# First attention of a four-layer block: score matmuls all on 72 rows, value matmuls in fours, split parts stored by chunk

## The chip, the cores and the metric

The kernel runs on one core of a Trainium2 chip. The time is the device time of one execution in microseconds, as the median of a few runs; beside it there is one profiled execution, whose span runs from its first to its last instruction. TensorE multiplies, VectorE, ScalarE and GpSimd compute on vectors, SyncE only issues DMAs here. The five engines run each its own program in order and meet at semaphores.

## The reference

Eight sublayers change one tensor `x` of shape (4, 256, 128): four pairs of a cross-attention to `ctx_1024` (same shape) and a feed-forward. Each adds its output times the tanh of a gate. The change touches the first one:

```python
    q = jax.nn.relu(query @ Wq + bq)          # query: layer norm of x, 2 x 16 heads of 8 per token
    k = jax.nn.relu(key @ Wk + bk)            # key, value: ctx_1024
    v = jax.nn.relu(value @ Wv + bv)
    scores = jnp.einsum('bqhd,bkhd->bhqk', qh, kh) / jnp.sqrt(jnp.float32(D))
    scores = jnp.where(causal[None, None], scores, jnp.float32(NEG))
    probs = jax.nn.softmax(scores, axis=-1)
    out = jnp.einsum('bhqk,bkhd->bqhd', probs, vh).reshape(B, S, H * D)
    out = out + q
    return _layer_norm(out, gamma, beta)
```

There are 16 heads of 8 columns and 256 tokens in each of 4 batches. The sublayer behind it routes each token to 2 of 9 experts (softmax, top 2, silu-gated, 352 inner columns); the others are three more attentions and three more feed-forwards, one of them with ternary and one with 4-bit weights.

## The kernel before, in words

The 1024 tokens are two halves (`u` = 0 and 1) of 512 tokens, four tiles of 128. Each engine's program is written per half and sublayer as a generator with phases. `weave` calls the phases in the order of one long string, `ORDER`: "0" is the next phase of half 0, "1" of half 1, "t" and "f" preparations of weights on VectorE. All engines use the same string, so it sets the order of work on each. Each half has four PSUM banks.

**Start.** SyncE and ScalarE load weights and inputs. Rows of biases and of later parameters go one by one into `rows_in`, TensorE turns them into `colv` and ScalarE copies that; the key and query activations (relu with bias, lines 1233 and 1238) take their bias from it. GpSimd makes masks, identities, `pick` and zeros first; TensorE waits for all 12 constants before its first instruction.

**Split parts.** A query or key value is split into three bf16 parts. ScalarE and VectorE write them into `parts0`, and SyncE stores them in DRAM (`q_rows`, `k_rows`) repeated so that 9 x 8 = 72 rows (`SPLIT`) hold all products of parts. `load_chunk` brings four heads (`HC4`, a chunk `c` of four chunks) back as 72 rows into `k_chunk` and `q_chunk`, two chunks at a time in buffers.

**Slots.** `slots0` makes 56 slots per half. For each chunk the first pass ("scan", 6 slots) multiplies query parts by key parts (72 rows), adds the causal mask (`ident_b` with `causal_b`, 128 rows), and VectorE takes the row maximum from PSUM (line 1564). A "top" slot turns the maxima, as three bf16 parts for four heads = 12 rows, into `tops`. The second pass ("weigh", 6 slots) multiplies keys by queries (72 rows), then subtracts the maximum with a matmul of `pick` by `tops`, on 12 rows, head by head, adds the mask, and ScalarE takes the exponential (line 1254) into `exps`, which lies on the same memory as `parts0`. Slots 0, 1, 3, 4 of a pass have two heads with 256 columns each (slots 0 and 3 of the first pass and 2 and 5 of the second have four heads with 128). Two slots later `att_values` multiplies the exponentials by the values (9 columns, the ninth gives the sum), each head in its own group of 32 columns, f32 and hence two instructions each in the trace. An "out" slot ends the chunk: the sums are turned, VectorE divides (line 1577). A slot waits for what emptied its bank three slots earlier.

All matmuls go through the helper of line 684. In the trace `late` is `k_chunk`, `qm` is `q_chunk`, `w` (or `w14`) is `pick`, `big` (or `big2`) beside it is `tops`, `big` with `FC` is `exps` with the values, `w_big` and `w12n` are expert weights.

While half 0's last slots run, half 1 is one and a half chunks behind. Half 0 then goes on to the routed feed-forward: norms, logits, top 2, ranks, positions (`pos`, line 1647), GpSimd scatters the tokens to DRAM rows, SyncE loads them by expert, TensorE turns them (line 889).

## Time and profile before

| | us |
|---|---|
| median of 3 runs (lowest, highest) | 627.85 (624.0, 631.09) |
| the profiled execution | 626.69 |
| its span | 625.0 |
| TensorE busy in it | 493.8 |
| VectorE | 336.2 |
| ScalarE | 211.5 |
| GpSimd | 77.5 |
| mean granted clock of TensorE | 0.789 |

The page gives busy times by engine, the same in 40 slices with TensorE's granted clock, the DMA queues, the chain of work that ended last, the costliest groups of instructions and the DMA issues. A group's line names the line of the code, the engine, the operation, what it writes and reads with partitions x elements, its count, its sum and the mean of one. "Granted clock" 1.00 is 2.4 GHz and 0.50 is 1.2 GHz. Matmuls are pipelined: the distance from one start to the next tells their price better than the duration of one. PEld are the loads of the stationary operand.

### The profile page before, as it was taken

To read this page: it belongs to the slowest core of one execution; us is meant where nothing else is said; L and a number is where in the kernel's file an instruction comes from. 1 tells how busy PE (TensorE), PEld (TensorE's weight loads), DVE (VectorE), ACT (ScalarE), POOL (GpSimd) and SP (SyncE) were. 2 spreads that over 40 slices of the span, in tenths; PEclk is the share of its full clock that TensorE was granted. 3 is DMA by queue.
4 is the path that set the end of the run, shared out by engine and by line. 5 is a ranking of instruction groups with operands and counts; after the bars stand their busy time and mean duration, and the time that the engine had idled before them with its cause. 6 is when DMAs were issued, how large, how long until landed. Compare 5 with 4: busy or idle time off the path is not lost.

```text
span 625.0 us, 8428 instructions
## 1 busy us (share of the span) xinstructions
PE 493.8 (79%) x2949; PEld 351.4 (56%) x2949; DVE 336.2 (54%) x1119; ACT 211.5 (34%) x468; POOL 77.5 (12%) x104
## 2 busy tenths in 40 slices
PE   4589999999989789967779978687674664698791
PEld 2334333444437779966667866576463343577791
DVE  2744322433495635544456867668877966626111
ACT  2211212232124323313057356232631432065560
POOL 5000000000051230141310010000000001301122
PEclk9755555995556889988689999888886786588896
DMA  5796651410006056254721000000000000230632
GB/s 116 224 310 173 206 149 33 133 39 2 0 30 175 15 170 174 79 150 137 236 61 39 1 2 0 1 0 2 0 0 2 1 0 1 63 114 17 171 87 63
DMA packets 63099, 49.61 MB, mean 79 GB/s; under 512 B 5169, under 2 KB 58578, under 8 KB 63058
## 3 DMA queue, kind: packets, MB, share of 16 engines
q1 hardware_dynamic: 59890, 45.34, 25.2%
q0 software_dynamic: 1536, 3.15, 1.6%
q10 hardware_dynamic: 1632, 0.59, 0.4%
q8 instruction: 23, 0.38, 0.3%
q14 instruction: 18, 0.15, 0.1%
HBM read 36.61 MB, written 12.45 MB: 79 GB/s over the span
## 4 chain that ended last, share of the span: by engine, by line
PE 51%; DVE 23%; issue 8%; DMA 6%; POOL 5%; ACT 5%; SPq 1%; POOLq 0%; DVEq 0%
PE ps L684 46%; POOL rstd L623 2%; DVE XN L1446 2%; DVE st L1462 2%; DVE late L1441 2%; DMA big<-xs_rows 1%; DVE X L1715 1%; ACT big L1207 1%; PE ps L709 1%; DVE sc L1487 1%; DVE qm L1441 1%; PE ps L814 1%; DVE qm L1446 1%; POOL xs_rows L642 1%; DMA xs_rows<-XN,pos 1%
## 5 line engine op out<-in xcount | busy, mean ns | idle before, releaser
L623 POOL TENSOR_TENSOR rstd<-veps,neg_half 128x4 f32<-128x4 f32 x22 | 22.4, 1016 | 402.2 <-DVE veps L1445 348.8
L1564 DVE TENSOR_REDUCE sc<-ps 128x2 f32<-128x512 f32 (+1 forms) x48 | 32.6, 691 | 70.8 <-PE ps L684 70.8
L1254 ACT ACTIVATE big<-ps 128x512 f32<-128x512 f32 x48 | 28.6, 597 | 98.8 <-PE ps L684 98.8
L684 PE MATMUL ps<-qm,late 128*128 128x128 f32 (+2 forms) x224 | 54.8, 312 | 1.1 <-ACT big L1179 0.8
L684 PE MATMUL ps<-qm,w_big 128*128 128x128 f32 x344 | 46.6, 286 | 0.0
L684 PEld LDWEIGHTS ps<-qm,w_big 128*128 128x128 f32 x344 | 43.7, 202 | 0.6 <-issue 0.5
L684 PE MATMUL ps<-w2t,big 128*128 128x128 f32 x312 | 39.9, 282 | 2.0 <-ACT big L1304 1.2
L684 PEld LDWEIGHTS ps<-w2t,big 128*128 128x128 f32 x312 | 38.4, 197 | 5.1 <-ACT big L1304 2.7
L684 PE MATMUL ps<-big,FC 128*9 128x256 f32 (+2 forms) x272 | 40.5, 455 | 0.0
L684 PE MATMUL ps<-big,w 12*128 12x128 bf16 (+1 forms) x128 | 39.8, 311 | 0.0
L684 PEld LDWEIGHTS ps<-qm,late 72*128 72x128 bf16 (+1 forms) x224 | 27.2, 156 | 21.9 <-issue 12.7
L1441 DVE TENSOR_TENSOR big<-ps,big 128x384 f32<-128x384 f32 x32 | 17.6, 555 | 34.8 <-PE ps L684 34.8
L1179 ACT ACTIVATE big<-ps 128x512 f32<-128x512 f32 (+3 forms) x46 | 21.8, 497 | 40.6 <-PE ps L684 24.4
L684 PE MATMUL ps<-w_big,big 128*128 128x128 f32 x236 | 33.5, 284 | 2.2 <-ACT big L1179 1.6
L684 PEld LDWEIGHTS ps<-w_big,big 128*128 128x128 f32 x236 | 30.3, 199 | 3.1 <-ACT big L1179 2.4
L1283 ACT ACTIVATE big<-ps 128x384 f32<-128x384 f32 x32 | 15.7, 491 | 48.0 <-PE ps L684 47.8
L1304 ACT ACTIVATE big<-ps,w1s 128x512 f32<-128x512 f32 x36 | 23.2, 690 | 16.0 <-PE ps L684 16.0
L684 PE MATMUL ps<-late,qm 72*128 72x128 bf16 (+1 forms) x128 | 26.8, 333 | 1.8 <-DMA qm<-q_rows 1.8
L1715 DVE SCALAR_TENSOR_TENSOR X<-ps,cw,X 128x128 f32<-128x128 f32 x72 | 20.2, 343 | 14.0 <-PE ps L684 13.9
L1446 DVE TENSOR_SCALAR XN<-X,mv,rstd 128x128 f32<-128x128 f32 x64 | 17.8, 342 | 18.2 <-POOL rstd L623 18.2
L684 PEld LDWEIGHTS ps<-big,w 12*128 12x128 bf16 x128 | 12.3, 96 | 24.0 <-issue 16.8
L684 PE MATMUL ps<-x_parts,w1t 128*128 128x512 f32 x72 | 23.5, 441 | 1.0 <-ACT big L1304 1.0
(318 smaller groups left out, 942.2 us busy)
## 6 DMA issues: line engine op xcount, KB each, us to landing
w_big<-in_L_ffn_W SPq DMA_DIRECT2D x16, 256.0 KB, 6.6
big<-xs_rows SPq DMA_DIRECT2D x12, 256.0 KB, 3.3
ys_rows<-big SPq DMA_DIRECT2D x12, 256.0 KB, 2.5
k_rows<-big SPq DMA_DIRECT2D x6, 384.0 KB, 4.9
q_rows<-big SPq DMA_DIRECT2D x6, 384.0 KB, 5.6
late<-k_rows SPq DMA_DIRECT2D x8, 288.0 KB
qm<-q_rows SPq DMA_DIRECT2D x8, 288.0 KB
w12n<-in_L_ffn_W SPq DMA_DIRECT2D x9, 256.0 KB, 3.7
```

The lines of the kernel that those rows point to most:

```text
L623: nc.gpsimd.tensor_tensor(rstd[:, k, :], veps[:, k, :], neg_half[:, :], ALU.pow).then_inc(S("rstd"), 1)
L642: nc.gpsimd.indirect_dma_start(xs_rows[u], bass.IndirectOffsetOnAxis(ap=pos[:, u, HT * k + t:HT * k + t + 1], axis=0), XN[:, tok(t, u), :] ...
L684: return nc.tensor.matmul(o, l, r, start=start, stop=stop, **at)
L1179: return nc.scalar.activation(o, i, ACT.Copy)
L1254: nc.scalar.activation(exps(u, n), bank(u, k % 3), ACT.Exp, scale=ATT).then_inc(S(f"ex{u}"), 1)
L1283: nc.scalar.activation(gated(u, b), lanes(u, b, 0), ACT.Silu).then_inc(S(f"g_{u}"), 1)
L1304: nc.scalar.activation(hidden(u, s % 4), bank(u, s % 3), ACT.Silu, scale=w1s[:, 0, s:s + 1]).then_inc(S(f"h{u}"), 1)
L1441: return nc.vector.tensor_tensor(o, x, y, op)
L1446: return nc.vector.tensor_scalar(o, x, s1, s2, op0, op1)
L1462: last = nc.vector.bn_stats(st[:, u, t, :], z[:, t, :])
L1564: last = nc.vector.tensor_reduce(to, bank(u, k % 3).rearrange("p (h k) -> p h k", h=4 if g < 0 else 2), AX, ALU.max)
L1715: last = nc.vector.scalar_tensor_tensor(out=xt, in0=bk(u, 3)[:, t, :], scalar=cw[:, tok(t, u), n:n + 1], in1=xt, op0=ALU.mult, op1=ALU.add)
```

## The change

- **72 rows.** The `pick` matmuls take `SPLIT` = 72 rows instead of 12. GpSimd zeroes `tops` once, so the 60 further rows add nothing.
- **Values in fours.** `att_values` does nothing for slots 0 and 3; at slots 1 and 4 it does all four heads of both slots (256 columns each). Visits per half fall from 24 to 16.
- **By chunk.** `by_depth` orders the columns of the key and query weights by chunk, depth, head, so that a chunk's parts lie on 32 partitions. `q_rows` and `k_rows` get a chunk dimension. Each of the 6 stores of a half becomes four of 32 partitions (96 KB), spread over the phases; `load_chunk` waits for its chunk's stores. The first exponential of a half waits for all 24.
- **Biases.** The two bias rows are loaded alone, put in the new order by VectorE, turned by TensorE and copied by ScalarE (`bqk`); `colv` follows later, without them.
- **Start.** Wk, Wq and Wv are loaded on ScalarE's queue, the inputs first on SyncE's; projections stand in another order; GpSimd makes the constants needed at once first and the others behind two roots; TensorE waits for 1 constant, then 5, then 12.
- **Order.** `ORDER` is another string in all of its parts; expert weights of the second sublayer are loaded from slot 4 on instead of 0.

```diff
 ORDER = """
-0001011000000000100000000001101110010001000000111001110111000101100001001001101111101101100100001011
...
+0001011010000011110100101000000000111011000000010000011011011000100010000100101111101111000100001011
...
-        q_rows = [nc.dram_tensor(f"q_rows{u}", [3, 3, HD, HEADS, HC], BF16).ap() for u in range(2)]
-        k_rows = [nc.dram_tensor(f"k_rows{u}", [3, 3, HD, HEADS, HC], BF16).ap() for u in range(2)]
+        q_rows = [nc.dram_tensor(f"q_rows{u}", [CHUNKS, 3, 3, HD, HC4, HC], BF16).ap() for u in range(2)]
+        k_rows = [nc.dram_tensor(f"k_rows{u}", [CHUNKS, 3, 3, HD, HC4, HC], BF16).ap() for u in range(2)]
...
+        def by_chunk(w):
+
+            return w.rearrange("p (c h d) -> p c d h", c=CHUNKS, h=HC4), "p (c d h) -> p c d h"
...
+            def store_keys(u, c):
+                for i in range(3):
+                    sp.dma_start(k_rows[u][c, :, i].rearrange("j d h t -> (d h) j t"), parts0(u, 0)[32 * c:32 * (c + 1), :, :]).then_inc(S(f"stored{u}"), 16)
+
+            def store_queries(u, c):
+                for j in range(3):
+                    sp.dma_start(q_rows[u][c, j].rearrange("i d h t -> (d h) i t"), parts0(u, 1)[32 * c:32 * (c + 1), :, :]).then_inc(S(f"stored{u}"), 16)
 
             def load_chunk(u, c):
-                for dst, src in ((k_chunk(u, c), k_rows[u]), (q_chunk(u, c), q_rows[u])):
-                    sp.dma_start(dst[0:SPLIT, :, :], src.rearrange("j i d h t -> (j i d) h t")[:, HC4 * c:HC4 * (c + 1), :]).then_inc(S(f"ld{u}_{c % 2}"), 16)
+                sp.wait_ge(S(f"stored{u}"), 96 * (c + 1))
+                for dst, src in ((k_chunk(u, c), k_rows[u][c]), (q_chunk(u, c), q_rows[u][c])):
+                    sp.dma_start(dst[0:SPLIT, :, :], src.rearrange("j i d h t -> (j i d) h t")).then_inc(S(f"ld{u}_{c % 2}"), 16)
 
             def l0_attention(L, u):
                 yield
                 need(sp, "kp", u)
-                for i in range(3):
-                    sp.dma_start(k_rows[u][:, i].rearrange("j d h t -> (d h) j t"), parts0(u, 0)).then_inc(S(f"stored{u}"), 16)
+                store_keys(u, 0)
                 yield
                 need(sp, "qp", u)
-                for j in range(3):
-                    sp.dma_start(q_rows[u][j].rearrange("i d h t -> (d h) i t"), parts0(u, 1)).then_inc(S(f"stored{u}"), 16)
-                yield
-                sp.wait_ge(S(f"stored{u}"), 96)
+                store_queries(u, 0)
                 load_chunk(u, 0)
-                load_chunk(u, 1)
+                yield
+                store_keys(u, 1)
+                store_queries(u, 1)
                 yield
                 for k, (what, c, i) in enumerate(SLOTS0):
+                    if k == 0:
+                        load_chunk(u, 1)
+                    if k == 0 or k == 3:
+                        if k == 3:
+                            sp.wait_ge(S(f"stored{u}"), 96 * 3)
+                        store_keys(u, 2 + k // 3)
+                        store_queries(u, 2 + k // 3)
...
-            pe.wait_ge(S("const"), 12)
-            for u in range(2):
-                pe.wait_ge(S(f"ld_c{u}"), 16)
-                turn(u, 2, lambda t: C[:, tok(t, u), :], "ct_ps")
+            pe.wait_ge(S("const"), 1)
...
-                    mm(o[:, j, :], pick[0:3 * HC4, h, :], tops(u)[0:3 * HC4, q0:q0 + n], False, False)
+                    mm(o[:, j, :], pick[0:SPLIT, h, :], tops(u)[0:SPLIT, q0:q0 + n], False, False)
...
             def att_values(u, c, i):
 
+                if i % 3 == 0:
+                    return
                 pe.wait_ge(S(f"ex{u}"), 6 * c + i + 1)
...
-                b, g = i // 3, i % 3
-                t = 2 * b + g // 2
-                q0, n, heads = (256 * b + P, P, range(HC4)) if g == 2 else (256 * b, 2 * P, (2 * g, 2 * g + 1))
-                for j, h in enumerate(heads):
-                    last = mm(bank(u, 3)[32 * h:32 * h + HD + 1, q0:q0 + n], values0[:, tok(t, u), HC4 * c + h, :],
-                              exps(u, 6 * c + i)[:, n * j:n * (j + 1)], g < 2, g == 2, tile_position=(0, 32 * h))
-                last.then_inc(S(f"pv{u}"), 1)
+                b, last = i // 3, i % 3 == 2
+                t, q0, n = (2 * b + 1, 256 * b + P, P) if last else (2 * b, 256 * b, 2 * P)
+                for h in range(HC4):
+                    src = exps(u, 6 * c + i)[:, P * h:P * (h + 1)] if last else exps(u, 6 * c + i - 1 + h // 2)[:, n * (h % 2):n * (h % 2 + 1)]
+                    ins = mm(bank(u, 3)[32 * h:32 * h + HD + 1, q0:q0 + n], values0[:, tok(t, u), HC4 * c + h, :], src,
+                             not last, last, tile_position=(0, 32 * h))
+                ins.then_inc(S(f"pv{u}"), 1 if last else 2)
...
                         act.wait_ge(S(f"s_ps{u}"), k + 1)
+                        if n == 0:
+                            act.wait_ge(S(f"stored{u}"), 96 * CHUNKS)
...
```

TensorE's order shows the values in fours. Before, from the end of a four-head slot of the second pass to the next value visit (`causal_t` closes a slot, `big,FC` are values, two or four heads):

```order
L684 MATMUL ps<-causal_t,ident_b 128x512
L684 MATMUL ps<-big,FC 9x256 x2
L684 MATMUL ps<-late,qm 128x256 x2
L684 MATMUL ps<-causal_b,ident_b 128x2x128
L684 MATMUL ps<-qm,late 128x256
L684 MATMUL ps<-big,w 128x256
L684 MATMUL ps<-qm,late 128x256
L684 MATMUL ps<-big,w 128x256
L684 MATMUL ps<-causal_t,ident_b 128x2x128
L684 MATMUL ps<-big,FC 9x128 x4
```

After the change, the same place of the program:

```order
L714 MATMUL ps<-causal_t,ident_b 128x512
L714 MATMUL ps<-big,FC 9x256 x4
L714 MATMUL ps<-late,qm 128x256 x2
L714 MATMUL ps<-causal_b,ident_b 128x2x128
L714 MATMUL ps<-qm,late 128x256
L714 MATMUL ps<-big,w 128x256
L714 MATMUL ps<-qm,late 128x256
L714 MATMUL ps<-big,w 128x256
L714 MATMUL ps<-causal_t,ident_b 128x2x128
L714 MATMUL ps<-big,FC 9x128 x4
```

Before, a visit like that of row 2 stood once more ahead of these rows, for the slot before; now one visit of four heads with 256 columns does both. The `big,w` rows are the picks: their columns and places are the same, only their rows change, which the order does not print.

SyncE's order at the start. Before: the three stores of half 0's keys and of its queries, the loads of two chunks, and half 1's stores (`k_rows0` is half 0's, each "x3" a store per repetition):

```order
L418 DMA k_rows0<-big 128x3x512 x3
L422 DMA q_rows0<-big 128x3x512 x3
L412 DMA late<-k_rows0 72x2048
L412 DMA qm<-q_rows0 72x2048
L412 DMA late<-k_rows0 72x2048
L412 DMA qm<-q_rows0 72x2048
L418 DMA k_rows1<-big 128x3x512 x3
L422 DMA q_rows1<-big 128x3x512 x3
```

After the change: chunk by chunk, 32 partitions each, half 1's stores between half 0's, up to the load of half 0's second chunk:

```order
L412 DMA k_rows0<-big 32x3x512 x3
L416 DMA q_rows0<-big 32x3x512 x3
L421 DMA late<-k_rows0 72x2048
L421 DMA qm<-q_rows0 72x2048
L412 DMA k_rows0<-big 32x3x512 x3
L416 DMA q_rows0<-big 32x3x512 x3
L412 DMA k_rows1<-big 32x3x512 x3
L416 DMA q_rows1<-big 32x3x512 x3
L421 DMA late<-k_rows1 72x2048
L421 DMA qm<-q_rows1 72x2048
L421 DMA late<-k_rows0 72x2048
L421 DMA qm<-q_rows0 72x2048
```

Further on in SyncE's order after the change, directly behind it, up to the last stores of half 0:

```order
L412 DMA k_rows0<-big 32x3x512 x3
L416 DMA q_rows0<-big 32x3x512 x3
L412 DMA k_rows1<-big 32x3x512 x3
L416 DMA q_rows1<-big 32x3x512 x3
L394 DMA w_r0<-in_L0_ffn_Wr 128x9
L412 DMA k_rows0<-big 32x3x512 x3
L416 DMA q_rows0<-big 32x3x512 x3
L394 DMA w_big<-in_L0_ffn_Wg 128x352
```

Six stores became 24, and the last six of half 0 moved behind twelve stores of half 1 and two of its loads.

## Rows read from the trace of the kernel before

**Rows 1.** The page, part 2: granted clock of TensorE in 40 slices, in tenths.
```profile
PEclk9755555995556889988689999888886786588896
```

**Rows 2.** Table of stretches: us, busy by engine, granted clock, DMA share, GB/s.
```profile
31.00:38.28 7.28, 4.81 (x26) 2.94 (x25) 6.10 (x19) 0.59 (x1) 0.00 (x0) 0.50 1.00 343
...
38.28:108.90 70.62, 70.62 (x323) 26.42 (x323) 21.89 (x52) 14.67 (x25) 0.00 (x0) 0.50 0.56 156
108.90:139.60 30.70, 30.34 (x225) 13.97 (x223) 12.37 (x35) 9.91 (x17) 0.00 (x0) 1.00 0.31 91
...
149.20:193.17 43.97, 41.25 (x205) 16.73 (x204) 29.50 (x118) 9.52 (x17) 10.46 (x13) 0.50 0.12 35
193.17:625.00 431.83, 322.73 (x2066) 277.20 (x2065) 251.55 (x847) 164.43 (x387) 57.83 (x61) 0.86 0.21 61
```

**Rows 3.** Timeline of TensorE at the low clock: start us, us.
```profile
43.20 0.29 PE L684 MATMUL ps<-qm,late 72*128 72x128 bf16 x1
...
45.47 1.03 PE L684 MATMUL ps<-big,FC 128*9 128x256 f32 x4
46.43 0.61 PE L684 MATMUL ps<-late,qm 72*128 72x256 bf16 x2
...
47.05 0.42 PE L684 MATMUL ps<-qm,late 72*128 72x256 bf16 x1
47.40 0.39 PE L684 MATMUL ps<-big,w 12*128 12x256 bf16 x1
...
48.69 0.62 PE L684 MATMUL ps<-big,FC 128*9 128x128 f32 x8
49.24 0.61 PE L684 MATMUL ps<-late,qm 72*128 72x256 bf16 x2
```

**Rows 4.** Timeline of TensorE at the high clock.
```profile
111.70 0.60 PE L684 MATMUL ps<-big,FC 128*9 128x256 f32 x4
112.24 0.39 PE L684 MATMUL ps<-late,qm 72*128 72x256 bf16 x2
...
112.58 0.27 PE L684 MATMUL ps<-qm,late 72*128 72x256 bf16 x1
...
113.63 0.41 PE L684 MATMUL ps<-big,FC 128*9 128x128 f32 x8
113.97 0.39 PE L684 MATMUL ps<-late,qm 72*128 72x256 bf16 x2
...
117.59 0.22 PE L684 MATMUL ps<-qm,late 72*128 72x128 bf16 x1
...
119.18 0.61 PE L684 MATMUL ps<-big,FC 128*9 128x256 f32 x4
```

**Rows 5.** Timeline: the first score matmuls and the first exponential.
```profile
30.79 0.58 PE L684 MATMUL ps<-late,qm 72*128 72x128 bf16 x4 [1.84 <-DMA qm<-q_rows]
...
39.98 0.60 ACT L1254 ACTIVATE big<-ps 128x512 f32<-128x512 f32 x1 [1.85 <-PE ps L684]
```

**Rows 6.** SyncE's queue: stores and first load; DMA issues with us to landing.
```profile
17.16 1.62 SPq L418 DMA_DIRECT2D k_rows<-big  x3
...
25.54 0.32 SPq L412 DMA_DIRECT2D late<-k_rows  x1
...
k_rows<-big SPq DMA_DIRECT2D x6, 384.0 KB, 4.9
```

**Rows 7.** VectorE, GpSimd and TensorE behind half 0's last output slot.
```profile
149.21 0.26 DVE L1577 RECIPROCAL sc<-ps 128x16 f32<-128x16 f32 x1 [11.43 <-PE ps L814]
...
176.78 0.16 DVE L1647 SCALAR_TENSOR_TENSOR pos<-sc,FB 128x4 uint32<-128x4 f32 x1
...
L1821 DVE TENSOR_REDUCE w1s<-w12n 128x9 f32<-128x2304 f32 x1 | 2.6, 2552 | 0.0
...
186.37 0.96 POOL L642 DMA_INDIRECT xs_rows<-XN,pos  x1 [0.30 <-issue]
...
193.17 3.62 PE L889 MATMUL ps<-ident,big 128*128 128x128 f32 x16
```

More of the change, by code:

```diff
@@ L126, in build @@
         colv = sb("colv", [P, n_cols])
+        bqk = sb("bqk", [P, 2])
         rowv = sb("rowv", [P, len(ROWS), P])
@@ L609, in _ @@
             nc.gpsimd.memset(values0[:, :, :, HD:HD + 1], 1.0).then_inc(S("const"), 1)
-            nc.gpsimd.iota(iota9[:, :], pattern=[[1, 16]], base=0, channel_multiplier=0,
-                           allow_small_or_imprecise_dtypes=True).then_inc(S("const"), 1)
-            for i in range(3):
-                nc.gpsimd.affine_select(out=pick, in_=pick, compare_op=ALU.not_equal, fill=1.0, base=-HC4 * i,
-                                        pattern=[[-1, HC4], [0, P]], channel_multiplier=1).then_inc(S("pool"), 1)
-                pool.wait_ge(S("pool"), 10 + i)
+            nc.gpsimd.memset(ones[:, :], 1.0).then_inc(S("pool"), 1)
@@ L675, in l3_ffn, with l0_attention @@
                 yield
-            weave({0: rsqrts_at(N0, 0, N0 - 1), 1: l0_ffn, 2: rsqrts_at(8, 0), 3: rsqrts_at(4 + 2 * E1, 0), 4: rsqrts_at(9, 0),
+            def l0_attention(L, u):
+                if u == 0:
+                    rsqrt()
+                yield
+                if u == 0:
+                    rsqrt()
+                    constants()
+                yield
+                for _ in range(N0 - 3):
+                    yield
+                rsqrt()
+                yield
+            weave({0: l0_attention, 1: l0_ffn, 2: rsqrts_at(8, 0), 3: rsqrts_at(4 + 2 * E1, 0), 4: rsqrts_at(9, 0),
                    5: rsqrts_at(8, 0), 6: rsqrts_at(14, 0, 9, 13), 7: l3_ffn})
@@ L834, in l0_attention @@
                 if u == 0:
-                    pe.wait_ge(S("colv"), 1)
+                    pe.wait_ge(S("bias"), 1)
                 made(mm(bank(u, 0), by_depth(0), XNT[:, cols(u)]), "q0_ps", u)
@@ L840, in l0_attention @@
                 yield
+                pe.wait_ge(S("ld_v"), 16)
+                for t in range(HT):
+                    last = mm(bk(u, 2)[:, t, :], CT[:, cols(u, t)], w_qkv[:, 2, :])
+                made(last, "v0_ps", u)
+                need(pe, "k0", u)
+                if u == 0:
+                    pe.wait_ge(S("ld_cols"), 16 * len(COLS))
+                    nc.tensor.transpose(bank(0, 1)[:, 0:n_cols], rows_in[:, :], ident[0:n_cols, 0:n_cols]).then_inc(S("colv_ps"), 1)
                 yield
                 for k, (what, c, i) in enumerate(SLOTS0):
+                    if k == 0:
+                        pe.wait_ge(S("const"), 5)
+                    elif k == 1 and u == 0:
+                        pe.wait_ge(S("colv"), 1)
+                    elif k == 7:
+                        pe.wait_ge(S("const"), 12)
+                        pe.wait_ge(S("pool"), 14)
                     if what == "out" and c == CHUNKS - 1:
@@ L1222, in _, with l0_attention @@
             act.dma_start(bsim[:, :], a["L1_xattn_b_sim"].rearrange("(o n) -> o n", o=1).to_broadcast([P, 1])).then_inc(S("ld_g"), 16)
-            for u in range(2):
+            def l0_attention(L, u):
                 need(act, "ct_ps", u)
                 made(copy(CT[:, cols(u)], bank(u, 2)), "ct", u)
-            def l0_attention(L, u):
+                yield
+                if u == 0:
+                    act.wait_ge(S("bias_ps"), 1)
+                    copy(bqk[:, :], bank(0, 0)[:, 0:2]).then_inc(S("bias"), 1)
+                    act.wait_ge(S("bias"), 1)
+                take_x(0, u)
+                need(act, "k0_ps", u)
+                nc.scalar.activation(FB[:, cols(u)], bank(u, 1), ACT.Relu, bias=bqk[:, 1:2])
+                made(nc.scalar.activation(parts0(u, 0)[:, 0, :], bank(u, 1), ACT.Relu, bias=bqk[:, 1:2]), "k0", u)
+                yield
+                need(act, "q0_ps", u)
+                nc.scalar.activation(FA[:, cols(u)], bank(u, 0), ACT.Relu, bias=bqk[:, 0:1])
+                made(nc.scalar.activation(parts0(u, 1)[:, 0, :], bank(u, 0), ACT.Relu, bias=bqk[:, 0:1]), "q0", u)
                 yield
```

128 lines of the change are left out of this document (63 added, 65 removed).

## Prediction

> **What bounds the kernel now.** I read the clock line of the page first, then the table of stretches, then the chain of waits for its two entry points, then TensorE's instructions one by one.
>
> The profiled execution spans 625.0 us and is timed at 626.69; the median of the runs is 627.85, so 1.7 us lie around the span and this execution is 1.2 us under the median. The page's clock line is at half speed in most slices from about 30 to 190 us [rows 1]. The stretches say where [rows 2]. From the first score matmul of the second pass at 38.28 to 108.90 TensorE is busy 70.62 of 70.62 us at a granted clock of 0.50 (1.2 GHz); from 108.90 to 139.60 it is as busy at 1.00 (2.4 GHz); then it falls to 0.50 again until the first attention ends at 193.17. No other engine comes near its span there, so up to 149 us TensorE alone sets the time. The remaining 431.83 us are later sublayers.
>
> Now single matmuls, start to start [rows 3, 4]. A two-head slot of the second pass (two score, two pick, one causal matmul, all of 256 columns) takes 47.05 to 48.69 = 1.64 us at the low clock, 1.05 at the high. A two-head scan slot, three matmuls of 256 columns, takes 46.43 to 47.05 = 0.62 and 0.34. Five matmuls at the scan's pace would be 1.03 and 0.57. So each step between a 72-row and a 12-row matmul costs (1.64-1.03)/4 = 0.15 us low, 0.12 high. The Trainium skill, TensorEngine Tiling (Array Packing), Tiling Modes, says that a change of tiling mode drains the engine; here the trace agrees with 0.12 to 0.15 us.
>
> A value visit of two heads takes 0.96 and 0.54 us, one of four heads with half the columns each 0.55 and 0.34 [rows 3, 4]. Twice the heads at half the columns costs 0.57 and 0.63 of it, so heads in different column groups overlap.
>
> **Check of these prices.** Between 38.28 and the last output slot of half 0 (149.20) stand 36 second-pass slots (24 of two heads, 12 of four), as many value visits, 36 scan slots (24 and 12), 6 maximum turns and 4 output turns. A four-head slot of the second pass is 43.20 to 45.47 = 2.27 low, 1.59 high; a four-head scan, 1024 columns instead of 768, I take as 0.83 and 0.45; the turns together 5.8 and 3.2 by columns. Low: 24x1.64+12x2.27 = 66.6, values 24x0.96+12x0.55 = 29.6, scans 24.9, turns 5.8: 126.9 us. High: 44.3+17.0+13.6+3.2 = 78.1. The stretch had 80.2 us low and 30.7 high: 80.2/126.9+30.7/78.1 = 1.03. The prices hold within 3%.
>
> **The change, part by part.** I cut the span in four.
>
> *Start to the first exponential.* Before, it starts at 39.98 [rows 5]. The new start drops waits: the bias columns come from two rows of their own, the key projection no longer waits for the other column loads, GpSimd's constants are cut in two. This can bring the first stores of split keys from 17.16 to about 15, and chunk 0 alone is stored and loaded before the scans, so the first score matmul can come from 30.79 to about 24 [rows 5, 6]. But the second pass is gated otherwise: its first exponential overwrites the split parts, so ScalarE waits for all 24 stores of its half. SyncE issues 6 stores in place of each 6 large ones before, 24 per half. By SyncE's order, 12 stores of half 1 come before the last 6 of half 0: 36 issues. One of the old 384 KB stores costs 1.62/3 = 0.54 us of SyncE, a load 0.32 [rows 6]; a 96 KB store has a quarter of the pieces, so between 0.32 and 0.54, and I take 0.37: 13.3 us. With three pairs of loads (2.1), three blocking waits for landings of 2.5 to 5 us each (k_rows landed in 4.9 behind others; I take 8 in all, since queued work covers part) and the last landing, the gate of half 0 is at 15+13.3+2.1+8+1 = 39.5. So this stretch gains about nothing: the earlier scans give TensorE work ahead of the gate instead (five scans of half 1, its maximum turn, two second-pass slots: 6.0 us low, 3.3 high).
>
> *From there to the last output slot of half 0 (109.2 us before).* Pick matmuls on 72 rows stream the same columns; what goes are the steps between row sizes: two-head slots become 1.03 and 0.57, four-head slots (1536 columns) 1.24 and 0.68. Values: two visits of two heads become one of four, priced as one two-head visit since its groups overlap (if they did not, it would be 1.9 and 1.1 and the sum 7 to 11 us more; the four-head visit of half the columns excludes that). The sum: low 24x1.03+12x1.24+12x0.96+12x0.55+24.9+5.8 = 88.4; high 21.9+10.6+13.6+3.2 = 49.3. At one clock this is 30% (low) or 37% (high) less than before.
>
> The clock is the larger half. TensorE was granted 0.50 for 70 us without a pause, and it rose at 108.9 [rows 2], behind some 3 us of values, scans and causal matmuls with no pick among them (the order of the program shows such runs only now and then). After the change every score matmul has 72 or 128 rows and there is no drain within a slot, so nearly all of its stream looks like that run. I take the high clock from about 10 us after the gate on. The Trainium skill, TensorE: Matmul & The Clock Gate, Part 1, ties the clock to how busy the engine was lately. By that alone the engine, never idle from 38 to 109 us, had to be at full clock, and the trace shows 0.50. What the pick's 12 rows or the drains do to it no row shows by itself.
>
> Sum: 49.3-3.3 = 46.0, first 10 us at low clock +4.4, half 1's own gate (its last 12 stores and a weight load later, near 50 us) +3, and waits of a few per cent now that ScalarE's exponential of 0.60 us [rows 5] is as long as TensorE's slot +3.7: 57.
>
> *Last output slot of half 0 to its first expert matmul (44.0 us before).* Before, TensorE filled this with half 1. Under it lies a chain of half 0 that the clock does not shorten: from its reciprocal at 149.21 through norm, residual, second norm, logits and ranks to positions at 176.78, then eight scatters until 187.33, load, and turns at 193.17 [rows 7]. VectorE is busy 29.50 us of the 44 [rows 2]; about 13 of them (two reductions of 2.55 each [rows 7], 18 scalings and small work) stand behind the positions in its order. The other 16.5, two turns to GpSimd for a root at about 1.1 each, and about 3.3 for turn, copy, logits and ranks on TensorE and ScalarE make 22, an estimate, against the 27.7 measured to the positions; the scatter and load take their 16.2 as before. With the half us at either end: 39. Only 5 us are given back here, however fast TensorE is.
>
> *The rest:* 431.8, taken as it is. The order string also differs there; I allow 5 us either way.
>
> **Sum:** 39.5 + 57 + 39 + 431.8 + 1.7 = 569 us.
>
> **The rivals.**
> *The clock stays as it was* (28% of that stretch high). Of the work 0.93 is left after the gate: 0.93/(0.28/49.3+0.72/88.4) = 67, +6 of waits = 73: 585 us. If it never rises: 82.4+3.6 = 86: 598. For it: scans alone at 30.79 to 36 did not raise it [rows 2]; the first pass has 72 rows as well. Against: what preceded the rise at 108.9. The rule just cited, read the other way (busy alone counts), would also leave the clock where it was: about 585.
>
> *Transfers bound.* The 48 stores of 32 partitions carry 4.6 MB, 13.4 us at the 343 GB/s of 31 to 38 us [rows 2]. Taken at half that rate they need 13.4 more, most of it ahead of the gates: 580 us. No row has a store of 32 partitions. The Trainium skill, SBUF — State Buffer, Door 1, says partitions 0 to 31 reach only 8 of the 16 ports; by it each such store would have half the bandwidth.
>
> *Better.* If the gate is at 33, the clock high at once (50) and the tail 36: 33+50+36+433.5 = 552.
>
> *Slower than before.* Stores that do not overlap: the gate of half 0 waits for 36 stores in series. The point from which it decides: the 58 us of gain over 36 stores, 1.6 us each on top of the 0.37 counted, so about 2.0 each. At the 4.9 us of a landing each it would be 15+36x4.9 = 191 for the gate: 720 us. Against: six 384 KB stores landed together within 8.4 us (17.16 to 25.54), 1.4 us each for four times the bytes.
>
> *The change does nothing for the time*, if TensorE were not the bound: excluded up to 149 us [rows 2].
>
> **How the numbers follow.** Forecast with a high clock 0.53 (555 to 577); clock in part or as before, or transfers bound 0.25 (577 to 592); never high 0.07 (592 to 603); better 0.12 (540 to 555); slower or no change 0.03. Range 546 to 595: about 0.08 below and 0.09 above are left out. About 1% (6 us) is what a measurement of this kernel can tell from no change; all cases but the last are faster by more: faster 0.97, same 0.01, slower 0.02.
>
> **What would show it.** The granted clock near 1.00 from about 50 us to the last output slot of half 0, which should start near 96; two-head slots of the second pass at 0.57 us; value visits of 4x256 columns at 0.54 (0.96 at low clock); the first exponential near 40 with its wait put down to a store; the reciprocal-to-positions chain near 22 us. The prediction is wrong if the clock stays at 0.50 with those matmuls, if exponentials wait for stores beyond 50 us, or if the later stretch of 431.8 us moves by more than 5.

## The result, and the profile after

The kernel after takes 584.03 us (median of 4 runs, 580.33 to 586.78), the one before 626.22 on the same chip (624.0 to 631.09): a ratio of 0.931, 95% interval 0.922 to 0.940. The forecast was 569, its range 546 to 595. The profiled execution of the kernel after spans 584.9 us at a mean granted clock of 0.824 (0.789 before). Executions of one kernel differ by 1 to 3% here, the longer ones at a lower mean clock (the profiled ones of e2, e5 and e11, 607, 579 and 586 us, are among these), so differences under some 5 us between kernels are told only as far as a trace shows their place.

The page's clock line, to be laid beside [rows 1]:

```profile
PEclk9956789965796999679799999796886796597896
```

The table of stretches of the kernel after (us; busy of PE, PEld, DVE, ACT and POOL; granted clock; DMA share; GB/s), cut at the first exponential, the last reciprocal of half 0's attention and its first expert matmul; it answers to [rows 2]:

```profile
31.00:44.34 13.34, 9.33 (x48) 5.32 (x46) 7.46 (x18) 0.59 (x1) 0.00 (x0) 0.50 0.77 220
44.34:109.88 65.54, 58.68 (x557) 34.60 (x558) 27.97 (x76) 27.34 (x48) 0.00 (x0) 0.82 0.75 218
109.88:147.70 37.82, 26.35 (x206) 15.44 (x204) 29.73 (x121) 9.48 (x17) 11.17 (x14) 0.67 0.09 27
147.70:584.90 437.20, 328.44 (x2065) 281.47 (x2065) 251.92 (x844) 166.72 (x389) 57.02 (x61) 0.84 0.21 62
```

The second row cut again by clock, TensorE alone:

```profile
44.34:54.50 10.16, 9.50 (x63) 0.51 0.70 204
54.50:61.30 6.80, 6.52 (x71) 1.00 0.79 228
61.30:65.86 4.56, 0.20 (x3) 0.86 1.02 271
65.86:78.50 12.64, 12.64 (x85) 0.51 0.92 272
78.50:109.88 31.38, 29.82 (x345) 1.00 0.66 191
```

The clock rises 10 us after the first exponential, falls within a stall of 4.4 us, and comes back 13 us after it. The stall ends with a load, and SyncE's queue shows why that is late. The first row below is half 0's last store of queries; the others are half 1's last stores, two groups of four loads of expert weights (a third group was issued from 42.86 on), then half 0's third chunk:

```profile
39.69 3.12 SPq L416 DMA_DIRECT2D q_rows<-big  x3
...
53.10 1.41 SPq L416 DMA_DIRECT2D q_rows<-big  x3
54.55 0.44 SPq L394 DMA_DIRECT2D w_big<-in_L_ffn_Wg  x1
...
57.47 0.94 SPq L394 DMA_DIRECT2D w_big<-in_L_ffn_Wd  x2
58.52 0.33 SPq L421 DMA_DIRECT2D late<-k_rows  x1
58.89 1.40 SPq L421 DMA_DIRECT2D qm<-q_rows  x1
```

TensorE's timeline at those two clocks. First the end of the stall and a two-head slot of the second pass at the low clock (five matmuls of 256 columns, from 73.76 to what follows at 74.82):

```profile
65.86 0.58 PE L714 MATMUL ps<-late,qm 72*128 72x128 bf16 x4 [4.36 <-DMA qm<-q_rows]
...
73.76 0.42 PE L714 MATMUL ps<-qm,late 72*128 72x256 bf16 x1
73.97 0.42 PE L714 MATMUL ps<-big,w 72*128 72x256 bf16 x1
...
74.61 0.42 PE L714 MATMUL ps<-causal_t,ident_b 128*128 128x256 bf16 x1
74.82 0.42 PE L714 MATMUL ps<-late,qm 72*128 72x128 bf16 x2
```

Such a slot at the high clock, 110.16 to 110.72, a value visit of four heads, 112.60 to 113.15, and a slot that a value visit follows, 113.50 to 114.14 (to [rows 3, 4]):

```profile
110.16 0.28 PE L714 MATMUL ps<-qm,late 72*128 72x256 bf16 x1
110.28 0.27 PE L714 MATMUL ps<-big,w 72*128 72x256 bf16 x1
...
110.72 0.27 PE L714 MATMUL ps<-qm,late 72*128 72x256 bf16 x1
...
112.60 0.62 PE L714 MATMUL ps<-big,FC 128*9 128x256 f32 x8
113.15 0.39 PE L714 MATMUL ps<-late,qm 72*128 72x256 bf16 x2
...
113.50 0.27 PE L714 MATMUL ps<-qm,late 72*128 72x256 bf16 x1
...
114.14 0.41 PE L714 MATMUL ps<-big,FC 128*9 128x128 f32 x8
```

A slot is 1.06 us low and 0.56 high, where [rows 3, 4] have 1.64 and 1.05. But the slots of [rows 3, 4] are followed by a value visit, and so is the one at 113.50, 0.64 us long (1.21 at the low clock, from 69.66): the change from a score matmul to values has a price of its own in both kernels. Like against like, a slot went from 1.64 to 1.21 and from 1.05 to 0.64 ahead of a value visit. The landmarks of [rows 5, 7] after the change, on ScalarE, VectorE and TensorE:

```profile
44.34 1.08 ACT L1300 ACTIVATE big<-ps 128x512 f32<-128x512 f32 x2 [5.68 <-DMA q_rows<-big]
...
109.88 0.26 DVE L1630 RECIPROCAL sc<-ps 128x16 f32<-128x16 f32 x1 [4.97 <-PE ps L843]
...
133.04 0.16 DVE L1700 SCALAR_TENSOR_TENSOR pos<-sc,FB 128x4 uint32<-128x4 f32 x1
...
146.76 0.17 DVE L1491 TENSOR_SCALAR veps<-mv 128x4 f32<-128x4 f32 x1
147.70 1.97 PE L929 MATMUL ps<-ident,big 128*128 128x128 f32 x8 [3.83 <-DMA big<-xs_rows]
```

The line at 146.76 begins half 1's first norm behind its attention.

### The profile page after: what moved, and what is told of

Same layout as the page of the kernel before. It is cut to its first block, busy times and chain, and to the rows that moved or that the text cites. A ratio compares the mean times of both kernels' runs of the same rounds, so it can differ in the third digit from the quotient of the medians.

```text
span 584.9 us, 8481 instructions
## 1 busy us (share of the span) xinstructions
PE 442.7 (76%) x2950; PEld 349.9 (60%) x2950; DVE 337.2 (58%) x1120; ACT 213.0 (36%) x471; POOL 79.9 (14%) x106
## 4 chain that ended last, share of the span: by engine, by line
PE 37%; DVE 26%; issue 10%; DMA 8%; POOL 8%; ACT 6%; SPq 4%; ACTq 1%; POOLq 0%; DVEq 0%
PE ps L714 32%; POOL rstd L640 3%; DVE st L1508 2%; POOL qm L670 2%; DVE XN L1492 2%; DVE late L1487 2%; DMA q_rows<-big 2%; ACT big L1247 2%; DMA qm<-ys_rows,pos 2%; DVE qm L1487 1%; DVE qm L1492 1%; DMA ys_rows<-big 1%; DVE X L1768 1%; DMA big<-xs_rows 1%; SPq L416 1%
## 5 line engine op out<-in xcount | busy, mean ns | idle before, releaser
L714 PE MATMUL ps<-qm,late 128*128 128x128 f32 (+2 forms) x224 | 47.0, 307 | 5.8 <-DVE sc L1617 4.2
L714 PEld LDWEIGHTS ps<-qm,late 72*128 72x128 bf16 (+1 forms) x224 | 29.6, 169 | 12.1 <-DVE sc L1617 4.5
L714 PE MATMUL ps<-big,w 72*128 72x256 bf16 (+1 forms) x128 | 31.5, 294 | 0.0
L714 PE MATMUL ps<-late,qm 72*128 72x128 bf16 (+1 forms) x128 | 23.7, 301 | 9.8 <-DMA qm<-q_rows 9.0
L1350 ACT ACTIVATE big<-ps,w1s 128x512 f32<-128x512 f32 x36 | 23.2, 692 | 11.0 <-PE ps L714 11.0
L714 PE MATMUL ps<-x_parts,w1t 128*128 128x512 f32 x72 | 24.9, 456 | 1.5 <-DVE x_parts L1487 1.5
L714 PEld LDWEIGHTS ps<-late,qm 72*128 72x128 bf16 x128 | 11.2, 115 | 22.6 <-issue 14.9
L670 POOL DMA_INDIRECT qm<-ys_rows,pos x16 | 15.7, 979 | 64.4 <-DMA ys_rows<-big 60.2
```

The lines of the kernel that those rows point to most:

```text
L670: nc.gpsimd.indirect_dma_start(picked(u, k)[:, t, :], None, ys_rows[u], bass.IndirectOffsetOnAxis(ap=pos[:, u, HT * k + t:HT * k + t + 1], ...
L714: return nc.tensor.matmul(o, l, r, start=start, stop=stop, **at)
L1350: nc.scalar.activation(hidden(u, s % 4), bank(u, s % 3), ACT.Silu, scale=w1s[:, 0, s:s + 1]).then_inc(S(f"h{u}"), 1)
```

## The experiments

Each of the 12 kernels is the one after, or the one before, with the edit shown. Landmarks are of the profiled executions: the first exponential, the last reciprocal of half 0's attention ("h0"), half 1's first norm ("h1"), the span. Ratios are to the kernel before on the same chip, with 95% intervals. In the session of the first four, the times of before scattered widely (601 to 647 us and one of 1312), so the first two have no ratio and the others wide ones; their own medians are the better guide.

| kernel | median us | ratio | first exp. | h0 | h1 | span | span-h0 | span-h1 |
|---|---|---|---|---|---|---|---|---|
| before | 626.2 | 1 | 39.98 | 149.21 | 196.28 | 625.0 | 475.8 | 428.7 |
| after | 584.0 | 0.931 (0.922-0.940) | 44.34 | 109.88 | 146.76 | 584.9 | 475.0 | 438.1 |
| e1 pick on 12 rows | 622.4 | | 44.65 | 146.24 | 190.33 | 619.1 | 472.9 | 428.8 |
| e2 pick on 64 rows | 607.7 | | 43.75 | 134.43 | 177.04 | 605.5 | 471.1 | 428.5 |
| e3 before, 72 rows | 582.4 | 0.943 (0.923-0.963) | 37.51 | 107.04 | 145.19 | 579.5 | 472.5 | 434.3 |
| e4 values in twos | 583.2 | 0.939 (0.922-0.957) | 43.91 | 113.09 | 148.11 | 585.7 | 472.6 | 437.6 |
| e5 weights later | 572.9 | 0.920 (0.912-0.927) | 43.12 | 103.09 | 139.68 | 577.4 | 474.3 | 437.7 |
| e6 half 0's stores first | 576.5 | 0.926 (0.919-0.934) | 45.32 | 105.46 | 142.12 | 574.4 | 468.9 | 432.3 |
| e7 old order behind | 584.1 | 0.938 (0.924-0.951) | 44.49 | 113.89 | 153.56 | 585.1 | 471.2 | 431.5 |
| e9 e5 and e6 | 578.8 | 0.929 (0.922-0.937) | 45.84 | 108.33 | 144.89 | 576.8 | 468.5 | 431.9 |
| e10 e5, merged stores | 576.9 | 0.921 (0.916-0.926) | 46.02 | 108.46 | 145.34 | 579.7 | 471.2 | 434.4 |
| e11 e3, values in fours | 579.5 | 0.924 (0.919-0.930) | 39.57 | 112.19 | 151.07 | 584.0 | 471.8 | 432.9 |
| e12 e5, half 0 ahead | 596.7 | 0.948 (0.943-0.952) | 43.93 | 106.78 | 167.13 | 595.0 | 488.2 | 427.9 |
| e13 e5 and e7 | 572.0 | 0.913 (0.906-0.919) | 42.77 | 102.61 | 142.26 | 570.4 | 467.8 | 428.1 |

**The rows of the pick matmul: e1, e2, e3.** The edit of e1; e2 has `0:64` in its place.

```diff
-                    mm(o[:, j, :], pick[0:SPLIT, h, :], tops(u)[0:SPLIT, q0:q0 + n], False, False)
+                    mm(o[:, j, :], pick[0:3 * HC4, h, :], tops(u)[0:3 * HC4, q0:q0 + n], False, False)
```

> The changed kernel with one edit: the pick matmul again on its 12 rows. Theory (the step between 72 and 12 rows costs time, and the clock is granted high only without it): two-head slots of the second pass take 1.64 us at the low and about 1.05 at the high clock again, the clock stays near 0.50 from 45 us to beyond 100, and the last output slot of half 0 moves from 109 to about 135 us; with a tail that gives a little back, about 610 us. Rival (the gain came from the values in fours and from the order; the 72 rows only stream the same columns): within 5 us of the changed kernel, 584 to 589 us.

> The changed kernel with the pick matmul on 64 rows, of which 52 are zeros: nearly as many rows as the score matmul, but another number. Theory A (what costs is the change between row sizes): slots as with 12 rows, 1.64 us low, 1.05 high, clock low, about 610 us. Theory B (the steps cost time, but the clock goes by how many rows are at work): slots of 1.05 us at a high clock, about 595 us. Theory C (only few rows cost): slots of 0.57 us, as the changed kernel, 584 us.

e3 makes the opposite edit in the kernel before, and GpSimd zeroes `tops` for both halves at the start.

> The kernel before with one edit: pick matmuls on 72 rows (the rest of the rows zeroed once by GpSimd at the start). Theory (this edit carries most of the gain, by the slots and by the clock): two-head slots 0.57 us, the clock high from about 50 us, the last output slot of half 0 some 40 us earlier than 149 us; with 5 us lost in the latency chain behind it about 590 us. Rival 1 (slots shorter, but the clock as before, high for 28% of the stretch): 0.28/55.7+0.72/99.9 gives 82 us for the second pass instead of 111, about 600 us. Rival 2 (the 72 rows do little without the values in fours and the new order): 615 us or more.

Undone alone, the 72 rows cost 38 of the 42 us (584.0 to 622.4; e1's ten runs lie between 613.4 and 630.8). Done alone, they bring the whole gain: 582.4 against 584.0 for all edits together. e3 came out 8 us better than expected. A two-head slot in e1's timeline, low clock, 68.89 to 70.40 = 1.51 us:

```profile
68.89 0.42 PE L714 MATMUL ps<-qm,late 72*128 72x256 bf16 x1
69.25 0.39 PE L714 MATMUL ps<-big,w 12*128 12x256 bf16 x1
...
70.40 0.42 PE L714 MATMUL ps<-qm,late 72*128 72x256 bf16 x1
```

And in e2's, high clock, 134.72 to 135.68 = 0.96 us (1.06 where a value visit follows, from 104.74):

```profile
134.72 0.28 PE L714 MATMUL ps<-qm,late 72*128 72x256 bf16 x1
134.92 0.28 PE L714 MATMUL ps<-big,w 64*128 64x256 bf16 x1
...
135.68 0.28 PE L714 MATMUL ps<-qm,late 72*128 72x256 bf16 x1
```

With 64 rows the slot is as long as with 12 (ahead of a value visit 1.06 against 1.05 in [rows 4]), against 0.64 with 72; theory C of e2 is out. Its time does not decide between A and B: three of its four runs took 607 to 609 us, near A's 610, the fourth, at a higher mean clock, 592.5, near B's 595. So the price is that of the step, not of few rows: (0.96-0.56)/4 = 0.10 us at the high clock, (1.51-1.06)/4 = 0.11 at the low, each for slots with the same kind of matmul behind them. It is not the price of every change of row count: the causal matmul has 128 rows beside 72, and in the slot of the kernel after from 73.76 on it starts 0.21 us behind the one before it and 0.21 us (74.61 to 74.82) before the next, like the 72-row ones among themselves. The Trainium skill, TensorEngine Tiling (Array Packing), Tiling Modes, says that a change of mode drains the engine; it names no size, and e2 agrees that 64 rows after 72 is such a change.

The clock, by stretches of TensorE. First e1, then e2, then e3:

```profile
44.65:98.00 53.35, 53.08 (x280) 0.50 0.66 186
98.00:111.00 13.00, 12.72 (x99) 1.00 0.98 285
111.00:140.00 29.00, 29.00 (x152) 0.50 0.07 21
```

```profile
43.75:98.50 54.75, 53.94 (x281) 0.50 0.65 183
98.50:111.00 12.50, 12.22 (x93) 1.00 0.97 286
111.00:140.00 29.00, 27.91 (x233) 1.00 0.07 23
```

```profile
37.51:58.00 20.49, 20.49 (x114) 0.50 0.92 253
58.00:107.04 49.04, 47.69 (x481) 0.99 0.62 174
```

With steps between row sizes within the slots the clock stayed at 0.50 for 53 to 69 us behind the first exponential (e1, e2, before); without them it rose after about 4 to 23 us in the eleven other kernels (4 in e4, 10 after, 21 in e3, 23 in e9). It did not always stay up: in five of these TensorE stood for a transfer or for what hung on one, and the clock fell to 0.50 within that time or less than 1 us behind it (4.36 us of idle time in the kernel after, 4.25 in e7, 3.60 and 2.04 in e4, 2.66 in e10, 2.93 in e11). What else decides is open: e1 and e2 run alike until 98 us, both rise there, then e1 falls at 111, busy for 29.00 of 29.00 us behind it, and e2 does not until 143, within an idle stretch. Over all their runs e1's mean clock was 0.76 to 0.79, e2's 0.81 to 0.845, so the number of rows seems to count too; two kernels are thin for that. The Trainium skill, TensorE: Matmul & The Clock Gate, Part 1, ties the clock to how busy the engine has been. By that alone e1, busy 53.08 of 53.35 us, had to be at 1.00; it was at 0.50.

**Values in fours: e4, e11.** e4 puts the old `att_values` back into the kernel after, e11 puts the new one into e3.

```diff
-                if i % 3 == 0:
-                    return
...
+                t = 2 * b + g // 2
+                q0, n, heads = (256 * b + P, P, range(HC4)) if g == 2 else (256 * b, 2 * P, (2 * g, 2 * g + 1))
```

> The changed kernel with the value visits as before: two heads each, 24 visits of 2x256 columns in place of 12 of 4x256 per half. Theory (heads in different column groups overlap, so a visit of two costs as much as one of four): 12 visits of 0.54 us more per half at the high clock, 6.5 us, a little more where the clock is low: 591 us, two-head visits at 0.54 us each. Rival (no overlap between groups beyond two heads; the visits of four cost what two visits did): no change, 584 us.

> The kernel before with pick matmuls on 72 rows and value visits of four heads; its stores, its start and its order as before. Theory (a visit of four heads costs as much as one of two): half 0's last output slot 6 us earlier than the 107.0 of the kernel with the 72 rows alone, end near 576. Rival (its share is lost in what TensorE waits for): within 3 us of 582. If it comes below 584, the new stores and the new order were of no use.

The price was right: a visit of two heads in e4 runs from 115.15 to 115.69 = 0.54 us, one of four in the kernel after 0.55.

```profile
115.15 0.61 PE L714 MATMUL ps<-big,FC 128*9 128x256 f32 x4
115.69 0.23 PE L714 MATMUL ps<-qm,late 72*128 72x128 bf16 x1
```

(The 12 visits of the expectation are those that the stretch up to h0 saves; per half it is 16 visits of two heads against 8 of four.) But the 6.5 us did not come: e4 is 0.8 us faster than the kernel after by median, e11 3 us faster than e3, both within what the runs scatter. The profiled e4 had a high clock for more of the stretch (mean 0.90 against 0.82) and still ended it 3.2 us later, which fits a real cost of about that size, covered by the clock; but its stalls differ as well (5.6 us in two against 4.4). e11 is no clean measurement either: TensorE stands 2.93 us up to 58.21 for a load of a chunk, and the clock is at 0.50 from there to about 81 us, where e3 has neither. By the medians I take 0 to 3 us for this edit; what it is worth without these stalls is not shown.

**What delays the middle: e5, e6, e9, e10.** In e5 expert `e`'s weights come at slot 4e + 20 instead of 4e + 4:

```diff
-                    if u == 0 and k >= 4 and k % 4 == 0 and k // 4 - 1 < E0:
-                        e = k // 4 - 1
+                    if u == 0 and k >= 20 and k % 4 == 0 and k // 4 - 5 < E0:
+                        e = k // 4 - 5
```

> The changed kernel with the expert weights of the second sublayer loaded 16 slots later, so that on SyncE no weight load lies between half 1's last stores and half 0's third chunk. Theory (the 4.4 us stall of TensorE at 61.3 us is this load, issued at 58.9 behind 12 weight loads, and the stall also costs the clock, 0.50 from 65 to 78 us): load issued near 54.7, no stall, clock 1.00 from 55 us on, the last output slot of half 0 near 100 instead of 109 us, end 576. Rival (the clock falls there anyway, the stall alone goes): output slot at 105, end 580. Rival 2 (half 1's chain behind the first attention sets the end, not half 0's): output slot near 100, end within 3 us of 584.

e5's queue and, below, its two stretches:

```profile
50.61 1.41 SPq L416 DMA_DIRECT2D q_rows<-big  x3
53.20 0.31 SPq L421 DMA_DIRECT2D late<-k_rows  x1
53.56 0.37 SPq L421 DMA_DIRECT2D qm<-q_rows  x1
```

```profile
43.12:63.00 19.88, 19.10 (x122) 0.50 0.77 221
63.00:103.09 40.09, 38.53 (x441) 0.99 0.85 247
```

The load is issued 5.3 us earlier, the stall is gone, the clock does not fall, and h0 comes 6.8 us earlier: 572.9 us, 11 less than after. The clock rose only at 63 us though, not at 55, so the theory's 100 for h0 became 103.

e6 issues all of half 0's stores before half 1's; e9 has both edits.

```diff
-                store_keys(u, 1)
-                store_queries(u, 1)
+                for c in range(1, CHUNKS if u == 0 else 2):
+                    store_keys(u, c)
+                    store_queries(u, c)
...
-                    if k == 0 or k == 3:
+                    if u == 1 and (k == 0 or k == 3):
```

> The changed kernel with all 24 stores of half 0 ahead of half 1's later ones on SyncE. Theory (the gate of half 0's first exponential is SyncE's queue of 36 stores and the waits in it): 24 stores at 0.43 us from 16.1 us, with landings about 30 to 34 us instead of 44.3 for the first exponential; half 1's own gate 3 to 5 us later; half 0's last output slot about 8 us earlier, end 577. Rival (stores are bound by their transfer, 32 partitions at a time): first exponential no earlier than 40. Rival 2: the gate comes early, but TensorE then lacks half 1's scans as filler, and the end stays within 3 us of 584.

> The changed kernel with both edits of SyncE's queue: expert weights 16 slots later, and all stores of half 0 first. If both theories hold, the first exponential comes near 32 us, there is no stall at the third chunk, the clock is high from about 45 us, half 0's last output slot is near 92 us, and the end near 569. If half 1's chain sets the end, it is no better than the better one of the two edits alone.

The gate theory fell for this edit. In e6 half 0's last store is issued by 30.17 us, but the first exponential comes at 45.32, later than with the old queue. Its queue (half 0's last stores, half 1's first ones, the load of half 1's first chunk), TensorE's timeline and ScalarE's:

```profile
28.76 1.41 SPq L416 DMA_DIRECT2D q_rows<-big  x3
...
31.66 1.40 SPq L416 DMA_DIRECT2D q_rows<-big  x3
34.53 0.31 SPq L421 DMA_DIRECT2D late<-k_rows  x1
```

```profile
39.62 0.59 PE L715 MATMUL ps<-late,qm 72*128 72x128 bf16 x4 [6.63 <-DMA qm<-q_rows]
...
45.32 0.60 ACT L1301 ACTIVATE big<-ps 128x512 f32<-128x512 f32 x1 [1.41 <-PE ps L715]
```

TensorE stands 6.63 us for half 1's first chunk, whose load moved behind those stores (issued at 34.53 instead of 29.43), and the first exponential, which comes behind half 1's scans in TensorE's order, now waits for TensorE. In the kernel after it was the stores: there TensorE had finished that first slot of the second pass by 39.83, and the exponential waited until 44.34 for a landing. The 7.5 us that e6 won came in the middle: half 0's third chunk was loaded at 58.0 to 58.7 us, little earlier than in the kernel after, but TensorE came to it later, so there was no stall, and the clock stayed at 1.00 from 59 to 110 us. e9 has no stall either; its clock rose only at 69 us, and it won 5, less than either edit alone.

e10 (on top of e5) stores chunks 1 to 3 of a half together, 96 partitions a store, in a layout where they can be:

```diff
-        q_rows = [nc.dram_tensor(f"q_rows{u}", [CHUNKS, 3, 3, HD, HC4, HC], BF16).ap() for u in range(2)]
+        q_rows = [nc.dram_tensor(f"q_rows{u}", [3, 3, CHUNKS, HD, HC4, HC], BF16).ap() for u in range(2)]
...
-                store_keys(u, 1)
+                store_keys(u, 1, CHUNKS)
```

> The kernel with later expert weights, and chunks 1 to 3 of a half stored together with 96 partitions at a time: 12 stores per half in place of 24, of about 0.5 us of SyncE each. Theory (the start is bound by SyncE's queue of 36 stores and its waits for them): first exponential near 36 instead of 43 to 45 us, half 0's last output slot near 96 instead of 103, end near 566. Rival (the first exponential comes behind half 1's scans in TensorE's order anyway): no earlier than 42, end within 3 us of 573.

No earlier start either: the first exponential at 46.02, behind an idle time of TensorE of 5.8 us for half 1's first chunk, whose load was issued at 33.94: half 0's merged stores stand ahead of it as in e6. The rival held for the start; 576.9 us is 4 above e5, and its trace shows a stall of 2.66 us for a chunk at 83.02, with the clock at 0.50 for 3 us behind it, that e5 does not have. So fewer and wider stores alone do not bring the start forward, as long as they delay half 1's first chunk.

**The order behind: e7, e12, e13.** e7 takes the string of before from character 105 on, where both strings have called 61 phases of half 0 and 43 of half 1. e12 (on e5) moves ten "1" from ahead of half 0's last output slot to behind it. e13 is e5 and e7.

```diff
-0001011010000011110100101000000000111011000000010000011011011000100010000100101111101111000100001011
+0001011010000011110100101000000000111011000000010000010101100000010000001011101110000000101110111011
...
```

> The changed kernel whose order string is that of before from the point on where half 0 has entered its routed feed-forward (61 phases of half 0, 43 of half 1, the same point in both strings). Theory (the 10 us of lead lost between half 1's first norm, 49.5 us ahead, and the end, 40 us ahead, are due to the new order behind the first attention): half 1's first norm near 147 us as now, end near 577. Rival (they are lost because half 1 now has nothing of half 0's long routed stage to hide under, whatever the order): end within 3 us of 584 or later.

> The kernel with later expert weights and an order in which ten phases of half 1 are moved from the stretch ahead of half 0's last output slot to the stretch behind it. Theory (the end follows half 0's last output slot by 469 to 476 us, as in every kernel so far, since half 0's chain behind it sets it and TensorE is idle for 30% there): output slot near 97 instead of 103, end near 568. Rival (half 1's work is then late and sets the end, or stands ahead of the chain on TensorE): output slot near 97, end 573 or later.

> The kernel with later expert weights, and behind half 0's first attention the order of before. Reading of the runs so far: where half 1 comes late, the end is its first norm plus 428 to 429 us (before, pick on 12, on 64 rows, half 0 first), where it comes early, the end is half 0's last output slot plus 469 to 475, and the changed order behind the first attention stands at the upper end of that (475, 474), the old one at 471. Theory (the old order is worth the 3 to 4 us): half 0's last reciprocal near 103, end near 103+471+2 = 569 to 572 at the same clock, the fastest so far. Rival (that spread is the clock's, which differs from run to run): within 2 us of 573, no difference.

e7 changed nothing (584.1). In its trace the stretch behind h0 is 3.8 us shorter than in the kernel after, but h0 came 4.0 later, with the clock at 0.50 from 66 to 86 us. e12 lost 24 us against e5 (592.7 to 602.6 against 570.4 to 579.1). Ahead of h0 TensorE was idle for 0.86 and 1.24 us up to 87.19, the clock was at 0.50 from 88 to 105 us, and h0 came later than in e5 instead of earlier. Behind h0 half 1's slots stood beside nothing but half 0's chain and could not fill TensorE: from 110 to 150 us it was busy for 18.4 of 40 us, with waits of 4.6, 4.4 and 7.6 us for half 1's maxima from VectorE. Half 1's norm came 27 us later than in e5, and the end with it. e13 is the fastest kernel by ratio (0.913), but by median 0.9 us from e5; the theory's 3 to 4 us for the old order are not shown.

The last two columns of the table belong together. In all kernels but e12 the end comes 467.8 to 475.8 us behind half 0's last reciprocal, wherever that lies between 102 and 149 us. And the end never comes less than 427.9 us behind half 1's first norm; before, e1, e2, e12 and e13 are at 427.9 to 428.8, the others 3 to 10 us above. This reads as two chains of which the later sets the end. In the kernel before, both were close to it; in the kernel after, half 1's norm is 49.5 us earlier, half 0's reciprocal 39.3, and the end 40.1: half 0's. It is a pattern over fourteen traces; e12 alone moved half 1 by itself, and the end went with it.

## Why the prediction was right, and where its terms were off

The sign, the mechanism and the range held; the median is 15 us above the forecast, and the sum's parts show where. It lies in the band of 577 to 592 us, to which the prediction gave 0.25 for a clock that is high only in part or for bound transfers, and not in the one of 555 to 577 for a high clock, with 0.53. The clock was indeed high only in part, but for a reason that the prediction did not name, the stall.

- **Price of the steps.** Right in kind, a little too high: 0.15 and 0.12 us a step were forecast; e1 and e2 against the kernel after give 0.11 and 0.10. The forecast set slots with a value visit behind them, which costs 0.08 to 0.15 us more in the kernel after too, against five matmuls without one. The slots forecast at 1.03 and 0.57 measure 1.06 and 0.56, and 1.21 and 0.64 ahead of a value visit.
- **The clock rises without them.** Right in kind: a mean of 0.82 over the stretch, where [rows 2] have 0.50 for 70.62 us, and e1, with that one edit undone, takes it back. The term was mis-sized. Forecast were 10 us at the low clock; measured are 10.16 + 12.64, since it rose as forecast and then fell behind the stall. At 49.3/88.4 = 0.56 of the work done per low microsecond, the 12.8 us more cost 5.7.
- **Middle, 57 forecast, 65.5 measured.** Beside those 5.7, the stall of 4.4 us for the third chunk was no term of the sum. The prediction named what moved past what on SyncE for the start, but did not follow the queue to this load, which now stood behind half 1's last stores and 12 weight loads, eight of them directly ahead of it. e5 moved only these weight loads: h0 6.8 us earlier. The sum's work holds: 22.8/88.4 + 38.2/49.3 = 1.03, where 0.93 plus waits was expected.
- **Start, 39.5 forecast, 44.3 measured.** The gate was what was forecast, a landing of half 0's stores ([5.68 <-DMA q_rows<-big] at 44.34); the step that failed is the price of a store's issue. The first began at 16.1 instead of 15; the 36 took 18.6 us of SyncE, 0.52 each instead of 0.37; the waits came to 5.6 instead of 8. The prediction held the stores alone for the gate, and there is a second bound close behind: half 1's first chunk, which TensorE's order wants before the second pass. In the kernel after it allowed the first exponential from 39.83 on; in e6 and e10, where half 0's stores went ahead of it, it set 45.32 and 46.02. Whether cheaper stores alone would have brought the start to 39.8 no run shows.
- **Chain behind, 39 forecast, 37.8 measured** from the last reciprocal (38.5 from the output slot); the reciprocal-to-positions part 23.2 instead of 22. Right. **Rest, 431.8 forecast, 437.2 measured.** Wrong, by 5.4 us, and so the prediction's own sign of being wrong (more than 5) came true; it is wrong as a pair with the step before it: the end follows half 0's last reciprocal by 475.0 us, as before by 475.8. The 6 us that half 0 won up to its first expert matmul (37.8 against 44.0) were nearly all lost again behind it. I had taken the rest as fixed from that matmul on, and the trace gave no ground for that. Where behind it they were lost is open. With the old order the traces have a shorter stretch behind h0 (471.2 against 475.0 in e7, 467.8 against 474.3 in e13), but the medians do not show it (584.1 against 584.0, 572.0 against 572.9).
- **Values in fours, 12 visits of 0.54 to 0.96 us fewer in the sum, 6.5 to 11.5 us.** The price per visit was right; the gain did not show in the medians (0 to 3 us), with stalls in both e4 and e11 that cover it.
- **Rivals.** "The clock stays as it was" (585) named the right time for a wrong reason: the clock rose, and stall, start and rest took the difference. "Transfers bound" (580) is not borne out: the 96 KB stores landed in 3.1 to 3.3 us (2.0 to 2.2 in e6), the 384 KB stores in 4.9 [rows 6], and e10's stores of 288 KB from 96 partitions took 5.3 to 6.4 and brought no earlier start; a half rate of such a store was not measured by itself.

What one line did is the main finding. Six edits were made together; the 72 rows, done alone in e3, give the same time as all six. The others cost about 7 us in the start (44.34 against 37.51), won about as much in the middle once they no longer stalled (60 us in e5, 69.5 in e3), and the pair with its queue mended (e5) is 9.5 us faster than e3 by median, though the ratios' intervals touch (0.920, 0.912 to 0.927; 0.943, 0.923 to 0.963).

## What to carry over

When matmuls with different row counts alternate, compare the distance start to start with that of equal ones, and with the same kind of matmul behind them: here 12 or 64 rows beside 72 had a price, 128 beside 72 had none. Padding the short one with zero rows costs no columns here, took 0.10 to 0.11 us off each step, and brought the high clock with it. When loads, stores and weights share one queue, follow the queue to every load that the bound engine will want in the next stage, not only to the one that gates the first; a stall of 4 us cost as much again through the clock. And before crediting a gain on one half to the end, ask by how much the other half's chain already held it.

## What the runs showed of the hardware that I had not expected

- TensorE, busy for 53 us without a pause worth naming, was granted 1.2 GHz throughout (e1), and in e3 for 20.5 us with no step between row sizes within its slots. Busy time alone does not explain the clock.
- The rise came at very different points of nearly the same stream: about 4 us behind the first exponential in e4, 20 in e5, 23 in e9. A kernel's time moves with it: e2's four runs were 592.5 us at a mean clock of 0.845 and 607 to 609 at 0.81.
- A matmul on 64 rows between two on 72 is as dear as one on 12, while one on 128 rows beside 72 costs nothing beyond its columns.
- A 32-partition store of 96 KB took SyncE 0.42 us to issue when nothing was in the way and up to 1.04 (the three from 39.69 on, 3.12 us), against 0.54 for the 384 KB one of [rows 6].
